# A transformer layer on one core: the maxima's bank and wait, and slot 1's low part on GpSimd

## The diff under test

The transposed maxima move from bank 1 of the scores by query to bank 0 of the scores by key, so the transposition waits for the exponentials that read that bank, and TensorE waits for `max_rows` behind the scores by query. ScalarE copies the maxima ahead of rounding the last probabilities of a tile. The low part of slot 1 goes from VectorE to GpSimd, between `scale_and_shift` and `max_parts`. VectorE's `hidden(c, 4)` comes ahead of the aggregation of mean and variance.

```diff
--- before.py
+++ after.py
@@ -297,12 +297,12 @@
 
         def on_pool(n):
 
-            return n % 8 in (0, 7) and n < 8 * NC - 1
+            return n % 8 in (0, 1, 7) and n < 8 * NC - 1
 
         def low_done(n):
 
             c, k = n // 8, n % 8
-            return (s_plo_pool, 2 * c + (2 if k == 7 else 1)) if on_pool(n) else (s_plo, 6 * c + k)
+            return (s_plo_pool, 3 * c + (3 if k == 7 else k + 1)) if on_pool(n) else (s_plo, 5 * c + k - 1)
 
         def halves(t, j):
 
@@ -324,7 +324,7 @@
             return tile, j % TPC, (b if j < TPC else 1 - b), n % NQ
 
 
-        max_cols_T = ps_s[1][:].bitcast(BF16)[0:SELR, 0:P]
+        max_cols_T = ps_t[0][:].bitcast(BF16)[0:SELR, 0:P]
 
         def w_bank(n):
             if n < EARLY:
@@ -577,6 +577,7 @@
 
             def transpose_max(t):
                 pe.wait_ge(s_nm, 4 * (t + 1))
+                wait(pe, s_exp, NQ * t - 1)
                 pe.transpose(max_cols_T, max_cols[:], identity_b[:]).then_inc(s_mT, 1)
 
             def scores_by_key(t, j, b, u):
@@ -718,8 +719,6 @@
                     j, u = k // NQ, k % NQ
                     t = TPC * c + j
                     ahead = slot_ahead(c, b, k)
-                    if u == 0:
-                        pe.wait_ge(s_mrow, t + 1)
                     if ahead is not None:
                         if k == NQ - 1:
                             pe.wait_ge(s_qaug, QA * (c + 2))
@@ -727,6 +726,8 @@
                             if is_first(c - 1):
                                 pe.wait_ge(s_open, 16)
                         scores_by_query(*ahead)
+                    if u == 0:
+                        pe.wait_ge(s_mrow, t + 1)
                     if not (is_last(c) and k > 5):
                         scores_by_key(t, j, b, u)
                     if is_last(c) and k in (5, 6):
@@ -924,9 +925,9 @@
                     t = TPC * c + j
 
                     exponentials(t, u)
-                    p_high(t, u)
                     if u == NQ - 1 and not (is_last(c) and j == 1):
                         max_out(t + 1, 1 - j)
+                    p_high(t, u)
                     if k < 4:
                         h_high(c, b, k + 2)
                     elif k >= 6 and not is_last(c):
@@ -1131,8 +1132,9 @@
                     elif k == 1:
                         if not is_last(c, 2):
                             dve.wait_ge(s_stats, c + 3)
+                        hidden(c, 4)
+                        if not is_last(c, 2):
                             mean_and_variance(c + 2)
-                        hidden(c, 4)
                     elif k == 2:
                         if not is_first(c):
                             y_low(c - 1)
@@ -1258,6 +1260,7 @@
                 p_low(8 * c)
                 if not is_last(c, 2):
                     scale_and_shift(c + 2, b)
+                p_low(8 * c + 1)
                 max_parts(TPC * c + 1, 1)
                 h_low(c, b, 3)
                 if not is_last(c):
```

## The computation

```python
xn = layernorm(x)                                  # over 256, no scale or shift
qkv = xn @ Wqkv.T + bqkv                           # 16 heads of 16
scores = q @ k.T / sqrt(16); mask = (j <= i) & (j >= i - 63)
y = softmax(where(mask, scores, -inf)) @ v
attn = y @ Wo.T + bo
h = silu(xn @ (w_gate / 127).T) * (xn @ (w_up / 127).T)    # integer weights
out = x + attn + h @ (w_down / 127).T
```

## The kernel as it stood

| | before |
|---|---|
| median of 3 runs | 471.92 us (468.74 to 472.82) |
| the profiled execution: time, and its span | 469.46 us, 467.7 us |
| TensorE busy (matmul) | 439.8 us, 94% |
| VectorE busy | 372.4 us, 80% |
| ScalarE busy | 330.5 us, 71% |
| GpSimd busy | 287.2 us, 61% |
| granted TensorE clock, mean | 0.992 |

### One profiled run, no edit

How to read it: one execution, slowest core, us unless ns; L and a number is a source line. 1 busy time by engine, 2 the same in 40 slices (tenths; PEclk the granted TensorE clock), 3 DMA queues, 4 the chain that set the end, 5 groups by cost and what they waited for, 6 DMA issues and landing times.

```text
span 467.7 us, 16951 instructions
## 1 busy us (share of the span) xinstructions
PE 439.8 (94%) x6305; PEld 402.9 (86%) x6305; DVE 372.4 (80%) x1667; ACT 330.5 (71%) x742; POOL 287.2 (61%) x434
## 2 busy tenths in 40 slices
PE   4899999999999999999999999999999999999996
PEld 3889898989898888989898898988888898988885
DVE  3657969797887979798887979788797978877975
ACT  4735887776767777776769677676877767675753
POOL 4754666575758567576758657576856757584520
PEclk9979999999999999999999999999999999999999
DMA  7893114252514324252413325242342425132001
GB/s 224 217 247 82 50 49 116 68 149 70 155 48 122 80 79 122 71 153 62 140 50 108 96 69 153 72 138 63 88 110 70 137 70 154 49 101 80 24 1 48
DMA packets 49363, 46.62 MB, mean 100 GB/s; under 512 B 4872, under 2 KB 48908, under 8 KB 49276
## 3 DMA queue, kind: packets, MB, share of 16 engines
q1 hardware_dynamic: 49280, 45.52, 35.1%
HBM read 8.54 MB, written 4.19 MB: 27 GB/s over the span
## 4 chain that ended last, share of the span: by engine, by line
PE 63%; ACT 13%; DVE 13%; issue 8%; DMA 1%; POOL 1%; SPq 0%; ACTq 0%; DVEq 0%; POOLq 0%
PE ps_d L437 40%; PE ps_s L572 5%; PE ps_t L588 5%; ACT raw_i L886 4%; PE ps_t L592 4%; DVE raw_i L1063 3%; DVE stats L1007 2%; ACT qk_f L857 2%; DVE y L1097 2%; ACT tanh_g L898 2%; PE ps_y L613 1%; PE ps_y L611 1%; PE ps_y L612 1%; ACT k_parts L857 1%; DVE tanh_g L1078 1%
## 5 line engine op out<-in xcount | busy, mean ns | idle before, releaser
L437 PE MATMUL ps_d<-xT_hi,w_hi 128*128 128x256 f32 x512 | 142.6, 301 | 4.3 <-DVE h_f L1082 3.3
L437 PE MATMUL ps_d<-xT_lo,w_hi 128*128 128x256 f32 x512 | 133.2, 284 | 0.0
L1063 DVE CUSTOM_DVE_ANT_0 raw_i<-ps_s,mask_rows 128x128 bf16<-128x128 f32 x512 | 117.1, 284 | 17.9 <-PE ps_s L572 17.8
L886 ACT ACTIVATE raw_i<-ps_t 128x512 f32<-128x512 f32 x128 | 76.7, 599 | 47.7 <-PE ps_t L592 47.6
L437 PEld LDWEIGHTS ps_d<-xT_hi,w_hi 128*128 128x128 f32 x512 | 98.5, 192 | 8.3 <-DVE h_f L1082 6.4
L437 PEld LDWEIGHTS ps_d<-xT_lo,w_hi 128*128 128x128 f32 x512 | 98.8, 193 | 0.0
L892 ACT ACTIVATE p_hi<-raw_i 128x512 bf16<-128x512 f32 x128 | 80.8, 631 | 5.1 <-PE ps_y L613 1.1
L1072 DVE TENSOR_TENSOR p_lo<-raw_i,p_hi 128x512 bf16<-128x512 f32 x97 | 74.0, 763 | 10.4 <-ACT p_hi L892 10.2
L1234 POOL TENSOR_TENSOR h_lo<-h_f,h_hi 128x256 fp32r<-128x256 f32 x96 | 76.4, 801 | 8.6 <-ACT h_hi L903 8.3
L588 PE MATMUL ps_t<-max_rows,mask_sel 112*128 112x128 bf16 x512 | 74.7, 222 | 0.1
L592 PE MATMUL ps_t<-q_aug,k_aug 97*128 97x64 bf16 x1024 | 74.0, 192 | 0.0
(11 more groups left out here) (141 smaller groups left out, 1147.3 us busy)
## 6 DMA issues: line engine op xcount, KB each, us to landing
k_aug<-k_parts SPq DMA_DIRECT2D x96, 160.0 KB, 2.8
q_aug<-q_parts SPq DMA_DIRECT2D x96, 128.0 KB, 2.5
x_in<-in_L_attn_x SPq DMA_DIRECT2D x16, 256.0 KB, 2.7
out_rows_dram<-out_rows SPq DMA_DIRECT2D x15, 256.0 KB, 2.1
v_win<-v_win SPq DMA_DIRECT2D x16, 136.0 KB, 2.6
v_win<-v_win SPq DMA_DIRECT2D x32, 68.0 KB, 2.2
raw_i<-in_L_ffn_w_gate SPq DMA_DIRECT2D x1, 768.0 KB, 7.9
raw_i<-in_L_ffn_w_up SPq DMA_DIRECT2D x1, 768.0 KB, 10.2
```

What stands on the lines that cost most here:

```text
L437: mm = pe.matmul(dst, a, m, start=first and n == 0, stop=last and n == len(pairs) - 1, skip_group_check=True)
L886: act.activation(p_f[:, u % 2], ps_t[u % 2][:], ACT.Exp).then_inc(s_exp, 1)
L1063: ins = dve.tensor_tensor_reduce(masked[:, u % 2, i], ps_s[u % 2][:, i * P:(i + 1) * P], mask_rows[:], -1.0, -2.0 * NEG, ALU.add, ALU.min, ...
```

## Expected

TensorE was taken to work through nearly all of a 26.8 us step. Added waits over 14 steps with normalisation cost 2 to 3 us, the last two steps give back about 1: 473.2 us, range 466.5 to 478.

## Timing with the edit

The kernel now needs 1.5% more time.

The changed kernel takes 476.26 us (median of 4 runs, 475.20 to 477.91) against 470.39 us for the kernel before beside it (468.74 to 472.82): a ratio of 1.0146, 95% interval 1.0098 to 1.0194; the two medians stand 5.9 us, 1.2%, apart. It is slower, by 1 to 2%. The profiled execution took 475.20 us, with a span of 473.3 us and a mean granted TensorE clock of 0.996.

A forecast was written before the change was run, and what follows sets the result against it.

The forecast's parts named there:

- the old ones: TensorE's waits per step: about half a microsecond for the row of maxima, a quarter where gate-and-up waits for the fifth hidden block.
- the likeliest case named: Whole kernel: a time within 1% of the kernel before, chance 0.62.
- The step's sum: Weighted sum 0.33 us later, less 0.1 to 0.2 gained before: a step grows by about 0.15 to 0.2 us.
- The old start of the weighted sum: TensorE's weighted sum, taken to start at 237.92 in the kernel before and to need slot 1's low part.
- VectorE was to gain 0.1 to 0.2 us: VectorE, nearly back to back from second hidden block to bias of v, gains only this from an earlier TensorE.
- 238.25: Forecast end of slot 1's low part on GpSimd: 1.17 us of work behind four small steps ending near 237.1.
- the last two steps give back: The last two steps, which have no normalisation, were to give back about 1 us.
- the 8.1 + 3.3 us of waits: TensorE's waits for the maxima and the hidden block: added up 11 us, not all of it reaching the end.
- The smaller loss: Gate-and-up's wait for the fifth hidden block, a quarter microsecond per step; moving the aggregation was to remove most of it.
- The way to the other side: GpSimd's low part lands before TensorE gets there: a step keeps about 0.5 us, 15 times; about 464.5 us.

## Review

### Why the prediction was right, and what it mis-sized

**The cause.** The change made the kernel slower because the low part of slot 1's probabilities came about 0.6 us too late for TensorE, in 13 of the 14 steps with normalisation. GpSimd does it behind the four normalisation steps, these wait for VectorE's aggregation, and the same change moves the aggregation behind a hidden block. TensorE's waits ahead of the weighted sum in slot 3, 8.1 us in 13, are new. With the low part put ahead of the normalisation and nothing else changed, they were gone and the kernel took 468.4 us instead of 476.26, 0.45% less than the kernel before (interval 0.24% to 0.65%). With the aggregation put back ahead of the hidden block instead, they were gone as well and the kernel took 470.2 us, as much as the kernel before (470.6).

**The mechanism was forecast, its size was not.** The prediction had the low part end later than TensorE's weighted sum had started, and a stall there in place of the old ones. That is what happened. It set the growth of a step at 0.15 to 0.2 us and the time at 473.2 us, 1.3 above the kernel before. A step grew by 0.57 us, from 26.80 to 27.37, and the median by 5.9 us. That the measured time lies in the range of 466.5 to 478 us owes something to the width of the range: the likeliest case named, within 1% of the kernel before (0.62), did not come, but slower by over 1% (0.23).

The step's sum was: the low part ends 0.33 us behind the weighted sum's old start, less 0.1 to 0.2 us gained before. Measured from GpSimd's low part of slot 7 in both kernels, the weighted sum starts at 8.59 us instead of 8.04, 0.55 later. The terms that were off:

- The old start of the weighted sum was read as 237.92, from the chain of waits. That row is only the last 0.03 us of the sum's second matmul (237.77 to 237.95); the timeline has the first at 237.74. This adds 0.18 us.
- VectorE was to gain 0.1 to 0.2 us when TensorE came earlier, and that was taken off the cost. It gained nothing: the bias of v starts 0.14 us after the instruction before it ended (259.75 against 259.19 + 0.42), where it was 0.12 before. The projection of v, which that bias waits for, itself waits for VectorE's third hidden block (0.37 us), and that block ends no earlier than it did.
- The low part ends 0.06 us earlier than forecast (8.49 us behind the low part of slot 7, where 238.25 would be 8.55). The aggregation was put off by 0.80 us and not 0.75: from the start of the step's normalised y to the aggregation it was 0.62 us before (233.94 to 234.56) and is 1.42 now (262.08 to 263.50). But from there to the end of the low part it took 2.83 us (263.50 to 266.33), where the forecast comes to 2.94.
- Between the end of the low part and the first matmul lie 0.10 us, for which the forecast had nothing.

So 0.33 + 0.18 - 0.06 + 0.10 = 0.55 us, with nothing to take off. The last two nearly cancel; the start that was read too late and the gain that did not come are what made the forecast too small.

Over 13 steps 0.57 gives 7.4 us, and the median grew by 5.9. In the two profiled executions, the 11 steps from the third normalisation to the fourteenth grew by 5.9 us (from 294.93, 100.96 to 395.89, to 300.82, 99.68 to 400.50); what lies ahead of them took 1.3 less, and what lies behind 1.0 more. The 1.3 need not be due to the change: there the kernel before ran 6.8 us, from 29.8 to 36.6, at a granted clock of 0.50, the lower of its two levels, which began at the end of a wait of 0.92 us for VectorE's maxima; the changed kernel kept 1.00 behind the same wait. The 1 us or so that the forecast had the last two steps give back is not there: from the weighted sum in slot 3 of the fourteenth step to the end it took 68.96 us before (398.74 to 467.7) and 70.18 now (403.12 to 473.3).

**The waits that were removed brought little, as forecast.** The forecast held that the 8.1 + 3.3 us of waits would not all reach the end, because VectorE is nearly back to back from the second hidden block to the bias of v. With the maxima's part of the change put alone on the kernel before (the other bank, the later wait, ScalarE's new order), the 8.1 us for the maxima were gone, the waits for hidden blocks rose from 3.3 us to 8.0, a step stayed at 26.80 us, and the time was 0.997 of before (0.993 to 1.000). The Trainium skill says under "Optimization Strategy" of its page "Perfetto Trace Analysis" to find the gaps on the engine that one optimises, and then to make what it waits for start sooner or end faster. These runs show a gap for which that brought next to nothing: the next thing that TensorE needs ended no earlier. The smaller loss, about 0.25 us a step for the fifth hidden block, seems to have reached the end: with the low part ahead of the normalisation these waits were gone and a step took 26.51 us; with the aggregation back in its old place they stood, nothing else was late, and a step took 26.80. No run has the aggregation's move by itself.

**The way to the other side was real, and one line away.** The prediction named a low part that lands in time as the case in which the kernel gets faster, by 0.5 us a step and to 464.5 us. With the low part ahead of the normalisation, and with the aggregation back in its old place, it landed in time. The first took 468.4 us, the second 470.2. The kernel before took 470.6 us beside them, so even the first gained only 2.2 us (1.1 to 3.1), where the prediction named 7.4 (471.92 to 464.5); a step kept 0.29 us of its gain, not 0.5, since the half microsecond for the maxima came back as a wait for the third hidden block.

**Rivals.** With ScalarE's order of the kernel before put back alone, the kernel took 475.6 us and kept the waits at the weighted sum. ScalarE's idle time in front of the maxima, 40.5 us in all against 19.1 before, costs nothing that these runs show. Nor does the other bank with its wait: the run with the maxima's part alone has both, at 0.997 of before.

### What to carry to other kernels

Work that goes to an idle engine is safest ahead of what waits there for somebody else: behind such a wait it takes over the lateness of the whole chain, although the engine has time to spare. Here that cost nothing while the chain was early and 8.1 us of waits once it came 0.8 us later. So follow the last to arrive from the moved work to its consumer, with all reorderings in place. And before you count a wait as a gain, look for what the engine needs next: when that ends at the same moment, the wait only changes its name.

### What the runs showed of the hardware that was not expected

The profile put 12 of the 13 new waits down to "issue" and named GpSimd's low part for only one. That the low part was the releaser showed in its end, 0.10 us ahead of the matmul, and in the run in which putting it earlier removed them. A wait that the profile gives to nobody is to be read against the program's list of waits.

On GpSimd one low part takes 1163 ns, on VectorE 685 ns (medians, changed kernel), for the same 128x512 tile. The Trainium skill, "GPSIMD Engine Reference", section "Engine selection", gives about twice as slow for elementwise work with two inputs; here it is 1.7 times, and the measurement decides.

VectorE's mean fell from 763 to 708 ns, but not because slot 1's had been dear: in the step shown it took 0.69 us. It was slot 2's that fell, from 1.14 us (at 238.47, kernel before) to 0.68 (at 266.39, changed kernel). Before, it ran beside GpSimd's low part of v (at 239.02, 1.58 us); in the changed kernel the two lie apart, and that one takes 1.13. With slot 1's low part ahead of the normalisation they overlap again, at 1.14 and 1.57 us. So each was about 0.45 us longer where the two overlapped; the reason is not shown.
